# Four segment sums of a graph network: running sums and gathers, or one-hot matmuls over merged tiles

## The edit

The edge tiles and node tiles are merged into one list of 784 steps (padded to 196 iterations of four). A step adds one edge tile into one node tile: a 128x128 one-hot matrix (which node of the tile does this edge belong to) as the stationary operand, times the 128 gathered rows, accumulated in one of 32 node slots in PSUM (eight banks). A new small stage mp, ahead of e0, works out for each step which edge tile and node tile it takes, as PSUM and SBUF offsets in a table of 16-bit numbers, and the counts that each wait needs; engines load these at run time into registers. m1 builds the one-hot matrices once, in 8 bits, and stores them (12.8 MB); p0 loads them into SBUF, where they stay, and ScalarE widens four of them per iteration to f32. Stages e2, n3, g1, g2, g3 and n4 become p0, p1, p2 and p3, each with one gather per edge tile and none at last edges. Layer norm moves into p0 with inverse roots worked out on VectorE; n2 also stores the node's own term, and n1's hop gather goes. What the new tables need is also computed in the first stage.

Cut to its core (the removed `edge_sums`, n3 and n4 are printed above; the tables of mp are left out):

```diff
-                    hops = gather_steps(pool, hop_tab, hop_rows, src_i, hop_got, sent,
-                                        lambda p, g: freed(p, hop_taken, g))
-                    unrolled(gather, add_bias, hops)
+                    unrolled(gather, add_bias)
...
-                    def take_hops(g, u, r):
-                        landed(v, hop_got, u, r, 16 * TPG)
-                        c = slice(g * TPG, (g + 1) * TPG) if isinstance(g, int) else bass.ds(g * TPG, TPG)
-                        v.tensor_copy(hop_i[:, c], hop_rows[:, u, :, 0])
-                        v.tensor_copy(hop_w[:, c], hop_rows[:, u, :, 1]).then_inc(hop_taken, 1)
-                    pipeline(v, (2, scales), (0, aggregates), (1, take_hops), (1, mix))
+                    pipeline(v, (2, scales), (0, aggregates), (1, mix))
...
+                    def one_hots(g, u, r):
+                        drained(v, hot_out, u, r)
+                        w = IPG * TPG
+                        cols = rel[:, g * w:(g + 1) * w] if isinstance(g, int) else rel[:, bass.ds(g * w, w)]
+                        v.tensor_tensor(hot[:, u], iota_n[:, :].unsqueeze(1).to_broadcast([P, w, P]), bc(cols, P),
+                                        ALU.is_equal).then_inc(hot_there, 1)
+                    pipeline(v, (2, take), (0, one_hots))
...
+                    def add_last_bias(g, u, r):
+                        ready(pool, x2_there, g)
+                        pool.sem_inc(sent, 1)
+                        freed(pool, u2_there, g)
+                        pool.sem_inc(sent, 1)
+                        pool.tensor_tensor(x2c[:, u], x2[:, u], row_bc(c_gcn[:, :]), ALU.add).then_inc(x2c_there, 1)
+                    unrolled((2, add_last_bias), gather, add_bias)
...
-                    def gcn_rows(g, u, r):
-                        ready(v, g_prod, g)
-                        drained(v, t_out, u, r)
-                        v.tensor_tensor(t2[:, u], pg[u][:, :].rearrange("p (k d) -> p k d", k=TPG), scalars(g, S_GCN),
-                                        ALU.mult).then_inc(t2_there, 1)
-                    pipeline(v, (0, neighbours), (2, scales), (3, gcn_rows), (1, update))
+                    def own_rows(g, u, r):
+                        ready(v, t2_there, g)
+                        ready(v, x2c_there, g)
+                        drained(v, x_out, u, r)
+                        for k in range(TPG):
+                            ins = v.scalar_tensor_tensor(out=u2[:, u, k, :], in0=x2c[:, u, k, :],
+                                                         scalar=scalar_of(g, S_ROOT, k), in1=t2[:, u, k, :],
+                                                         op0=ALU.mult, op1=ALU.add)
+                        ins.then_inc(u2_there, 1)
+                    pipeline(v, (0, neighbours), (2, scales), (3, own_rows), (1, update))
...
+                    def gcn_rows(g, u, r):
+                        ready(act, g_prod, g)
+                        drained(act, t_out, u, r)
+                        freed(act, u2_there, g)
+                        for k in range(TPG):
+                            ins = act.activation(t2[:, u, k, :], pg[u][:, k * D:(k + 1) * D], ACT.Copy,
+                                                 scale=scalar_of(g, S_GCN, k))
+                        ins.then_inc(t2_there, 1)
...
+        class Merge:
+            def __init__(self, S, table):
+                self.table = table
+                self.ring = S.sb("ring", [P, LEAD * D])
+                self.hot = S.sb("hot", [P, TPG, ROWS])
+                self.acc = S.ps("acc", [P, BANKS * ROWS])
+                self.got = [S.sem(f"got{i}") for i in range(RING)]
+                self.arrived, self.sent, self.hot_there, self.steps, self.free = (
+                    S.sem(n) for n in ("arrived", "sent", "hot_there", "steps", "free"))
+            def bank(self, g):
+                b = g % BANKS
+                return self.acc[:, b * ROWS:(b + 1) * ROWS]
+            def bank_rows(self, g):
+                return self.bank(g).rearrange("p (k d) -> p k d", k=TPG)
+            def gathers(self, pool):
+                for g in range(GROUPS + 1):
+                    if g >= RING and g < GROUPS:
+                        over = nc.values_load(ring_row[0:1, g - RING:g - RING + 1], engines=[mybir.EngineType.Pool],
+                                              min_val=1, max_val=STEPS, skip_runtime_bounds_check_because=KEPT)
+                        pool.wait_ge(self.steps, over)
+                        pool.sem_inc(self.sent, 1)
+                    for k in range(TPG if g < GROUPS else 0):
+                        t = g * TPG + k
+                        slot = t % LEAD
+                        pool.indirect_dma_start(out=self.ring[:, slot * D:(slot + 1) * D], out_offset=None,
+                                                in_=self.table[:, :],
+                                                in_offset=bass.IndirectOffsetOnAxis(ap=src_i[:, t:t + 1], axis=0))\
+                            .then_inc(self.got[g % RING], 16)
+                    if g > 0:
+                        pool.wait_ge(self.got[(g - 1) % RING], 16 * TPG * ((g - 1) // RING + 1))
+                        pool.sem_inc(self.arrived, 1)
+            def widen(self, act, t):
+                if t >= TPG:
+                    act.wait_ge(self.steps, TPG * (t - TPG + 1))
+                act.copy(self.hot[:, t % TPG, :], s8[:, t, :]).then_inc(self.hot_there, 1)
+            def sums(self, pe):
+                for t in range(ITERS):
+                    _, at = nc.values_load_multi_w_load_instructions(
+                        step_row[0:1, t, 0:2 * TPG], engines=[mybir.EngineType.PE], min_val=0, max_val=(LEAD - 1) * D,
+                        skip_runtime_bounds_check_because=KEPT)
+                    _, needs = nc.values_load_multi_w_load_instructions(
+                        step_row[0:1, t, 2 * TPG:2 * TPG + 2], engines=[mybir.EngineType.PE], min_val=1,
+                        max_val=GROUPS, skip_runtime_bounds_check_because=KEPT)
+                    pe.wait_ge(self.arrived, needs[0])
+                    pe.wait_ge(self.free, needs[1])
+                    pe.wait_ge(self.hot_there, t + 1)
+                    for k in range(TPG):
+                        ins = pe.matmul(self.acc[:, bass.ds(at[TPG + k], D)], self.hot[:, t % TPG, k * P:(k + 1) * P],
+                                        self.ring[:, bass.ds(at[k], D)], start=False, stop=False, skip_group_check=True)
+                    ins.then_inc(self.steps, TPG)
+            def complete(self, v, g):
+                over = nc.values_load(node_row[0:1, g:g + 1], engines=[mybir.EngineType.DVE], min_val=1, max_val=STEPS,
+                                      skip_runtime_bounds_check_because=KEPT)
+                v.wait_ge(self.steps, over)
...
+            merge = Merge(S, t2_tab)
...
+                    def seed(h):
+                        landed(v, u_in, h % 2, h // 2)
+                        v.tensor_copy(merge.bank(h), flat(u2[:, h % 2])).then_inc(merge.free, 1)
+                    def take(g, u, r):
+                        merge.complete(v, g)
+                        if g >= HELD:
+                            v.wait_ge(x_out[g % HELD], 16 * (g // HELD))
+                            v.wait_ge(centred, g - HELD + 1)
+                        v.tensor_tensor(x3[:, g % HELD], merge.bank_rows(g), cols(gcn_b, g), ALU.mult).then_inc(x3_there, 1)
+                    def refill(g, u, r):
+                        ready(v, x3_there, g)
+                        if g + BANKS < GROUPS:
+                            seed(g + BANKS)
+                        freed(v, moments, g)
+                        for k in range(TPG):
+                            ins = v.bn_stats(stats[:, u, k, :], x3[:, g % HELD, k, :])
+                        ins.then_inc(sums, 1)
+                    def aggregate(g, u, r):
+                        ready(v, sums, g)
+                        for k in range(TPG):
+                            ins = v.bn_aggr(mv[:, g * TPG + k, :], stats[:, u, k, :])
+                        ins.then_inc(moments, 1)
...
+                    def centre(g, u, r):
+                        ready(v, scaled, g // BATCH)
+                        drained(v, z_out, u, r)
+                        for k in range(TPG):
+                            ins = v.tensor_scalar(z0[:, u, k, :], x3[:, g % HELD, k, :], mv[:, g * TPG + k, 0:1],
+                                                  col(scale, g, k), ALU.subtract, ALU.mult)
+                        ins.then_inc(centred, 1)
+                    def floor(g, u, r):
+                        ready(v, centred, g)
+                        v.tensor_scalar(flat(z0[:, u]), flat(z0[:, u]), 0.0, None, ALU.max).then_inc(z0_there, 1)
+                    v.memset(blank[:, :], 0.0).then_inc(blanked, 1)
+                    v.wait_ge(opened, BANKS)
+                    for h in range(BANKS):
+                        seed(h)
```

(141 more changed lines are left out.)

495 lines of the change are left out of this document (326 added, 169 removed).

## What the kernel has to compute

```python
h = jnp.maximum(_layernorm(x), 0.0)
x = x + _L2(h, W, b, edge_index)       # one segment sum
h = jnp.maximum(_layernorm(x), 0.0)
x = x + _L3(edge_index, h)             # three segment sums
...
def _L2(x, W, b, ei):                  # ei with self loops
    h = x @ W.T
    deg = segment_sum(ones, col)
    norm = deg[row] ** -0.5 * deg[col] ** -0.5
    return segment_sum(norm[:, None] * h[row], col, n) + b
...
def _L3(ei, emb):
    norm = dinv[src] * dinv[dst]
    x = acc = emb
    for _ in range(3):
        x = segment_sum(x[src] * norm[:, None], dst, n)
        acc = acc + x
    return acc / 4
```

## Baseline

| | us |
|---|---|
| median of 3 runs | 8109.29 (8101.3 to 8114.02) |
| the profiled execution | 8088.98 |
| its span | 8087.3 |

### Profiler output for the unedited kernel

One profiled execution on the slowest core, in us unless ns is written; L12 is line 12 of the kernel. 1 busy time (PEld: TensorE's weight loads), 2 busy tenths in 40 slices (PEclk: granted clock), 3 DMA queues, 4 the chain that ended last, 5 costly groups with the idle time before them and its releaser, 6 DMA issues. The chain is left out here.

```text
span 8087.3 us, 107811 instructions
## 1 busy us (share of the span) xinstructions
PE 4836.4 (60%) x24080; PEld 3535.5 (44%) x24080; DVE 4613.3 (57%) x11759; ACT 2771.6 (34%) x6282; POOL 4885.8 (60%) x4911
## 2 busy tenths in 40 slices
PE   4659998999999988676667774330013345445200
PEld 3437776666666655454445553320003334344100
DVE  6976676666666611399978883238852233333222
ACT  3545553333333344222235442115531133322000
POOL 0016665555555567655556666777767777677777
PEclk8877888999999999888989996555555565665555
DMA  5545564444444333244467774347763367766556
GB/s 168 171 125 191 193 196 151 134 133 135 132 133 133 114 108 106 88 146 147 148 202 232 233 230 119 104 121 229 225 171 104 103 171 195 182 148 151 146 149 147
DMA packets 1040953, 1256.22 MB, mean 155 GB/s; under 512 B 251224, under 2 KB 657814, under 8 KB 1040658
## 3 DMA queue, kind: packets, MB, share of 16 engines
q10 hardware_dynamic: 503282, 566.80, 19.9%
q0 software_dynamic: 181888, 388.46, 19.5%
q1 hardware_dynamic: 355680, 299.97, 13.3%
HBM read 685.16 MB, written 571.96 MB: 155 GB/s over the span
## 5 line engine op out<-in xcount | busy, mean ns | idle before, releaser
L1047 PE MATMUL n_py<-r_w_agg,n_aggt 128*128 128x384 f32 x3136 | 1077.4, 487 | 1.1 <-DVE n_x L1102 1.1
L1685 DVE TENSOR_TENSOR_SCAN g_run<-r_keep,g_run,g_pt 128x512 f32<-128x512 f32 (+1 forms) x294 | 376.1, 1279 | 991.1 <-PE g_pt L1661 614.3
L423 POOL DMA_INDIRECT g_rows<-r_tab,r_hop_i x784 | 752.7, 960 | 306.4 <-issue 237.3
L423 POOL DMA_INDIRECT e_rows<-b_tab,r_src_i x392 | 424.3, 1083 | 796.7 <-issue 659.6
L401 ACT ACTIVATE n_h<-n_x,n_ln_shift,n_ln_scale 128x128 f32<-128x128 f32 x1568 | 645.5, 482 | 373.8 <-DVE n_ln_shift L394 373.8
L1047 PEld LDWEIGHTS n_py<-r_w_agg,n_aggt 128*128 128x128 f32 x3136 | 566.4, 191 | 313.3 <-ACT n_aggt L1138 1.3
L1661 PE MATMUL g_pt<-g_diag,g_rows 128*128 128x128 f32 x1568 | 361.8, 404 | 544.2 <-DMA g_rows<-r_tab,r_hop_i 539.6
L411 PE MATMUL g_pt<-r_ident,g_rows 128*128 128x128 f32 x392 | 109.1, 434 | 896.0 <-DMA g_rows<-z_tab,r_src_i 896.0
L423 POOL DMA_INDIRECT e_rows<-m_tab,r_src_i x392 | 370.5, 945 | 356.4 <-DVE e_scaled L1378 232.1
L1661 PEld LDWEIGHTS g_pt<-g_diag,g_rows 128*128 128x128 f32 x1568 | 313.6, 297 | 610.7 <-issue 469.7
L423 POOL DMA_INDIRECT n_e<-e_tab,r_last_i x392 | 432.5, 1103 | 142.9 <-issue 114.6
(11 more groups left out here) (262 smaller groups left out, 12870.7 us busy)
## 6 DMA issues: line engine op xcount, KB each, us to landing
e_tab<-e_res ACTq DMA_DIRECT2D x98, 1024.0 KB
e_tab<-e_res ACTq DMA_DIRECT2D x98, 776.0 KB
h_tab<-n_h ACTq DMA_DIRECT2D x196, 256.0 KB, 3.5
n_h<-h_tab SPq DMA_DIRECT2D x196, 256.0 KB
x_tab<-n_x ACTq DMA_DIRECT2D x196, 256.0 KB
n_x<-x_tab SPq DMA_DIRECT2D x196, 256.0 KB
r_tab<-g_res ACTq DMA_DIRECT2D x196, 256.0 KB
a_tab<-g_tot ACTq DMA_DIRECT2D x196, 256.0 KB
```

Of the source, the lines that this page charges most:

```text
L423: pool.indirect_dma_start(out=dst[:, k, :], out_offset=None, in_=table[:, :], in_offset=bass.IndirectOffsetOnAxis(ap=index[:, t:t + 1], ax ...
L1047: pe.matmul(py[k][:, :], aggt[:, q, k * P:(k + 1) * P], w_agg[:, q, :, :].rearrange("p j n -> p (j n)"), start=(q == 0), stop=False, skip_ ...
L1685: v.tensor_tensor_scan(run[:, u, :], m, pt[u][:, :], run[:, 1 - u, ROWS - 1:ROWS], ALU.mult, ALU.add).then_inc(scanned, 1)
```

## Measured

New time over old: 1.0749, so slower.

The changed kernel took 8711.28 us (median, 8701.42 to 8719.87) against 8109.9 us: ratio 1.0749, 95% interval 1.0732 to 1.0766. It is 7.5% slower. The span of the profiled execution is 8699.7 us against 8087.3, 612 us more.

| us | before | changed | n2 reordered | and TensorE's steps as constants |
|---|---|---|---|---|
| start to n2's first gather | 4108.7 | 4197.7 | 4232.4 | 4217.4 |
| n2 | 802 | 1502 | 915 | 913 |
| e2 to n4, or the passes p0 to p3 | 3176 | 3000 | 2999 | 2176 |
| span | 8087.3 | 8699.7 | 8146.3 | 7306.3 |

The account below looks back on a forecast made before the run. It took GpSimd's issue of gathers to bound the four passes, with TensorE as second limit: 8109 - 800 saved + 80 for TensorE + 120 elsewhere, about 7510 us, 8 in 10 between 7270 and 7850.

Parts of the forecast that it names:

- a third GpSimd task per group costs 30 us: In n2, with VectorE 644 and GpSimd 501 of 800 us busy, one more GpSimd task per group adds 30 us.
- 2380 us by gathers: Four passes, paced by GpSimd's gathers: p0 640 us, the three others 580 each, sum 2380, so 800 saved.
- 80 for TensorE: In the four passes, uneven steps and ten register loads per iteration on TensorE's queue add 80 us in all.
- 20 us a pass: In each pass, TensorE's uneven steps and ten register loads per iteration cost 20 us.
- The 50 to 70 us: In each pass, a register load and waits per group on GpSimd add an estimated 50 to 70 us to the gathers.
- the stages ahead of n2: Before n2: nothing gained in n1, 20 us lost in m1, 70 us for mp and its tables.
- The rival that the prediction named: In the passes, TensorE's sequencer doesn't run ahead: 4.1 us per iteration, passes 3210 us, time about 8270; slower given 0.10.
- dropping n1's hop gather gives nothing: In n1, TensorE is the bound (1452 of 1558 us), so removing the hop gathers saves nothing.
- the one-hot matrices hide under m1: In m1, VectorE is busy 121 of 580 us, so building the one-hots hides; 20 us lost.
- the new tables cost a serial stretch: The new stage mp and its tables are a serial chain ahead of e0, costing 70 us.
- each gather still takes 0.95 us: In the passes, each pass keeps 392 gathers, about 510 us; before, 392 cost 370 us busy and 144 between them.

## Looking back

### Why the prediction was wrong

**The main cause of the slower kernel is one wait in the wrong place, in stage n2.** A new task on GpSimd (the last bias added to the layer's result x2 of two groups back) was put ahead of each group's gathers. GpSimd works through its queue in order, so the gathers of a group could start only when VectorE had finished the group before, and VectorE then stood until they landed. n2 grew from 802 to 1502 us, all else together grew shorter by 88. With that task moved behind the gathers and nothing else altered, the kernel took 8144.1 us instead of 8711.3. With the wait alone put into the kernel before, without its work, that kernel went from 8115 to 8688 us.

**The step that failed:** the prediction said of n2 that "a third GpSimd task per group costs 30 us". It priced the task by its work on an engine with room (it takes 1.27 us) and did not ask what the task waits for and what stands behind it in the queue. Everything needed was in the diff: x2 is what VectorE makes late in a group, and the list of tasks had the new one first. The task's 30 us became 700: 587 by its place (1502 us with the task ahead of the gathers, 915 behind them), and 113 that stay with it behind them. In that run VectorE was busy 757 us of the 915, where it had been busy 644 of 802. The prediction gave it nothing more to do there; by the trace the node's own term costs it 44 us more than what it replaced, and one small operation that the change did not touch costs 57 us more.

**The step that was mis-sized:** the passes. The prediction had 2380 us by gathers plus 80 for TensorE; the changed kernel took 3000. What was set too low was the price of choosing operands at run time, "20 us a pass". In TensorE's own queue eight offsets take 1.9 to 3.2 us to load in most iterations and two wait counts 0.52 us; with the register operations behind them, an iteration whose matmuls take 2.07 us took 3.2 to 4.5 us, a pass 720 to 765 us. With the offsets and wait counts written into the program as constants, and n2's task behind the gathers, the kernel took 7313.4 us, 831 less than with the task moved alone, and the passes took 2176 us. That is less than the 2380 of the forecast: 594 us for p0 against 640, and 514, 517 and 541 against 580 each. So gathers do bound a pass once the loads are gone. The 50 to 70 us that the forecast added for each pass, for waits and a register load on GpSimd, were a guess that no row shows; with them in place p1 and p2 took 514 and 517 us, next to 500 to 525 for a hop before. The Trainium skill, page "Runtime: NRT & Kernel Launch", section "Instruction fetch mechanics", gives about 200 ns per register for loads from HBM, by which eight would take 1.6 us as an estimate; these loads read from SBUF, and the trace has 0.24 to 0.4 us per register.

Together the two steps make the error. The forecast was 1201 us too low: n2 has 670 of it (700 against 30), the passes 540 (3000 against 2460), and the stages ahead of n2 came out as forecast in sum (89 us against 90).

**The rival that the prediction named** was that TensorE's sequencer does not run ahead, so that each iteration pays its ten loads on top of four matmuls, 4.1 us, with 8270 us as the end. The loads did set the pace, at 3.83 us an iteration on average (3000 us over 784 iterations), but not on top of the matmuls: the load of eight starts while the matmuls before it run, and an iteration is as long as its loads and register operations, with the matmuls beneath. Nor did this make the kernel slower than before: with n2's task moved and the loads kept it ended at 8144 us, 0.3% above the old time. The 7.5% came from n2. So two faults stood in the kernel, and the prediction had one of them as a tail risk and the other not at all. With both mended it took 7313 us, inside the range that was forecast; but those constants hold for these edges alone, so this is no kernel for another graph.

**What held:** that dropping n1's hop gather gives nothing, as TensorE bounds n1 (its stretch took 1572 us with the gather gone, 1558 with it); that the one-hot matrices hide under m1 (18 us more, from 535 to 553, to the load that follows its last store; in the table of the kernel before, m1's row runs on to 3405 us although e1's first gather is issued at 3378); that the new tables cost a serial stretch (the first gather of e0 comes 65 us later, 70 forecast); that each gather still takes 0.95 us.

**What stays open:** what lengthens the load of eight from 1.9 to about 3 us (once to 4.06), and with it an iteration from 3.2 to 4.5 us (in the middle of p2, 63 of 76 loads over 2.25 us run while VectorE works on the sum of a finished group, and none of the 80 shorter ones does; no run parts that from the loads and stores around it); what each of the two operations named above would give back in n2 if it were taken away; and how much of the passes' gain is due to the clock, whose mean rose from 0.50 to about 0.7 with the constants.

### What to carry to other kernels

Price a new task on an in-order queue by its wait and by what stands behind it, not by its duration: put tasks that wait for the end of a group behind the issues that feed the next one. When two engines wait for each other as often as there are groups (98 of 98 here), and neither is busy for more than half of the stage, look for such a loop before looking for work. A table that steers an engine at run time costs that engine's queue its load time in every iteration; ask the trace for the load's own line, since it counts as no engine's work, and compare it with the work it must hide under.

### What the runs showed of the hardware

A register load from SBUF takes 0.25 to 0.29 us per register at the median: eight in 1.98 us and two in 0.52 us on TensorE's queue, one in 0.29 us on VectorE's. In 146 of 784 iterations the load of eight takes more than 2.8 us. Two registers per four matmuls cost nothing (7313.8 us against 7313.4 with none); ten, with the register operations that use them, made an iteration 3.2 to 4.5 us long, where its matmuls take 2.07.

A tiny VectorE operation can take as long as a large GpSimd one. With n2's new task behind the gathers the 128x12 `n_wsum`, 173 ns at the median before, has a median of 893 ns, and it ends when GpSimd's addition does (start, duration; `n_x2c` is the new task):

```profile
4705.26 1.26 POOL L1679 TENSOR_TENSOR n_x2c<-n_x,r_c_gcn 128x512 f32<-128x512 f32 x1
4705.53 1.02 DVE L1700 TENSOR_SCALAR n_wsum<-n_sums 128x12 f32<-128x12 f32 x1 [0.21 <-DMA n_sums<-e_tab,r_last_i]
```

GpSimd's ends at 4706.52, VectorE's at 4706.55. Of its 98 runs 94 start during a GpSimd addition, and none of these ends before that addition; the other four take 173 or 174 ns. In the changed kernel `n_wsum` takes 173 to 175 ns throughout. The Trainium skill, page "SBUF — State Buffer", section "SBUF: two separate sides", says that VectorE and GpSimd share a pair of ports under an exclusive lock, which VectorE takes for operations in a two-port mode or with two SBUF inputs, and which one instruction holds to its end. The trace agrees, with 0.17 us against 1.02; in which mode `n_wsum` runs, no run here shows. Part of the 113 us by which n2 stays longer than before lies here (all its 98 together take 75 us, against 18 before).
